# Linear attention and co-attention of a four-layer decoder: the output products of a batch placed in the round of the next batch

**Trace summary.** One profiled execution on the slowest core, in us unless ns is written; L12 is line 12 of the kernel. 1 busy time (PEld: TensorE's weight loads), 2 busy tenths in 40 slices (PEclk: granted clock), 3 DMA queues, 4 the chain that ended last, 5 costly groups with the idle time before them and its releaser, 6 DMA issues. The chain is left out here.

```text
span 2369.5 us, 37661 instructions
## 1 busy us (share of the span) xinstructions
PE 2107.8 (89%) x12788; PEld 1466.2 (62%) x12788; DVE 1673.9 (71%) x3561; ACT 1216.1 (51%) x2586; POOL 1148.7 (48%) x1343
## 2 busy tenths in 40 slices
PE   6999789667899997759999999999999986979889
PEld 3666557556588875545666666666666644647666
DVE  5778777654788884667777777777766665379578
ACT  6888645322466654535445454444444443444455
POOL 5332027101499981137676766667665623004255
PEclk8999979866999998979999999999999997989899
DMA  1000006000566630022343333343443341000085
GB/s 50 2 2 2 7 21 155 8 6 22 125 153 157 155 83 24 1 70 59 96 101 76 99 84 95 79 108 79 92 92 78 73 89 43 8 1 1 14 201 125
DMA packets 65048, 161.92 MB, mean 68 GB/s; under 512 B 8139, under 2 KB 19147, under 8 KB 57560
## 3 DMA queue, kind: packets, MB, share of 16 engines
q1 hardware_dynamic: 64856, 159.50, 28.9%
HBM read 156.46 MB, written 3.01 MB: 67 GB/s over the span
## 5 line engine op out<-in xcount | busy, mean ns | idle before, releaser
L2636 PE MATMUL bank<-l2h_og,l2h_wo 128*128 128x512 f32 x512 | 260.4, 593 | 1.6 <-DVE LNT L2897 1.6
L2746 ACT ACTIVATE l2h_pr<-twin,l2h_nmx 128x512 f32<-128x512 f32 x256 | 176.0, 688 | 150.5 <-PE bank L2625 104.9
L2738 ACT ACTIVATE l2h_prT<-bank 128x512 f32<-128x512 f32 x256 | 151.9, 593 | 194.6 <-PE bank L2625 194.6
L1215 POOL TENSOR_TENSOR l1m_hid_lo<-l1m_hid,l1m_hid_hi 128x512 fp32r<-128x512 f32 x128 | 210.3, 1663 | 46.0 <-ACT l1m_hid_hi L1142 45.6
L2900 DVE TENSOR_REDUCE l2h_nmx<-twin 128x2 f32<-128x1024 f32 x128 | 156.1, 1220 | 90.7 <-PE twin L2614 90.6
L2975 POOL TENSOR_TENSOR l2h_vs<-l2h_vg 128x256 f32<-128x256 f32 x256 | 192.9, 754 | 19.9 <-DVE l2h_vg L2873 19.9
L2873 DVE TENSOR_TENSOR l2h_vg<-bank,l2h_gv 128x512 f32<-128x512 f32 x256 | 174.9, 683 | 34.2 <-POOL l2h_vs L2975 20.9
L2885 DVE TENSOR_TENSOR l2h_og<-bank,l2h_gt 128x512 f32<-128x512 f32 x256 | 173.1, 680 | 3.8 <-PE bank L2636 2.7
L2970 POOL TENSOR_TENSOR l2h_plain<-l2h_plain,l2h_rotated 128x512 f32<-128x512 f32 x64 | 82.6, 1291 | 169.5 <-DVE l2h_rotated L2866 169.5
L2625 PE MATMUL bank<-ident,l2h_pr 128*128 128x128 f32 x1024 | 160.8, 279 | 0.0
L2625 PEld LDWEIGHTS bank<-ident,l2h_pr 128*128 128x128 f32 x1024 | 116.7, 140 | 66.9 <-issue 43.4
(11 more groups left out here) (625 smaller groups left out, 5823.3 us busy)
## 6 DMA issues: line engine op xcount, KB each, us to landing
l2h_gt<-l2m_gate_rows SPq DMA_DIRECT2D x128, 512.0 KB, 7.3
l1m_c<-l1m_weights SPq DMA_DIRECT2D x62, 512.0 KB, 6.5
l3m_c<-l3m_weights SPq DMA_DIRECT2D x30, 512.0 KB, 6.6
l0m_c<-l0m_weights SPq DMA_DIRECT2D x14, 512.0 KB, 6.8
l1m_w<-in_l1m_pairs SPq DMA_DIRECT2D x32, 192.0 KB, 6.5
l2h_fresh<-in_l2m_wqkv SPq DMA_DIRECT2D x8, 768.0 KB, 4.2
l2h_wo<-in_l2m_wo SPq DMA_DIRECT2D x8, 512.0 KB, 3.9
l0m_w<-in_l0m_pairs SPq DMA_DIRECT2D x8, 192.0 KB, 5.3
```

Of the source, the lines that this page charges most:

```text
L1215: nc.gpsimd.tensor_tensor(hid_lo[:, h % RING, :], hid[:, h % HELD, :], hid_hi[:, h % RING, :], ALU.subtract)\
L2636: nc.tensor.matmul(ybank[:, :], wo[s][:, e, :], og[:, e % 4, :], start=(e == 0), stop=(e == E - 1))\
L2738: nc.scalar.activation(prT[:, j // 2 % 2, h, :, j % 2 * P:(j % 2 + 1) * P], tbank[:, :].rearrange("p (c q) -> p c q", c=TPB), ACT.Copy).th ...
L2746: nc.scalar.activation(pr[:, h, :], sbank[:, h, :], ACT.Exp, bias=nmx[:, k % 2, h:h + 1], accum_out=rs[:, g % 2, t, h:h + 1]).then_inc(exp ...
```

**Old kernel.**

- time, median of 3 runs: 2374.95 us (2374.86 to 2377.97)
- profiled execution: 2371.28 us, span 2369.5 us
- linear attention, 440 to 498 us: TensorE / VectorE / ScalarE busy, granted clock: 36.77 / 30.41 / 12.15 us of 58, 0.71
- co-attention, 507 to 562 us (the last batch ends after it, near 570): 43.17 / 27.10 / 9.12 us of 55, 0.72
- GpSimd in both stretches: 0.00 us
- whole span: PE / DVE / ACT / POOL busy: 89% / 71% / 51% / 48%

**Computes.**

```python
def _L1_attn_ref(x, wq, wk, wv, wo, bo):
    NUM_HEADS = 16
    EPS = 1e-06

    def _split_heads(t, h):
        b, s, d = t.shape
        return t.reshape(b, s, h, d // h).transpose(0, 2, 1, 3)
    h = NUM_HEADS
    q = _split_heads(x @ wq.T, h)
    k = _split_heads(x @ wk.T, h)
    v = _split_heads(x @ wv.T, h)
    qf = jax.nn.elu(q) + 1.0
    kf = jax.nn.elu(k) + 1.0
    k_sum = jnp.sum(kf, axis=-2)
    denom = jnp.sum(qf * k_sum[:, :, None, :], axis=-1, keepdims=True) + EPS
    kv = jnp.einsum('bhsd,bhse->bhde', kf, v)
    q_kv = jnp.einsum('bhsd,bhde->bhse', qf, kv)
    out = q_kv / denom
    b, _, s, dh = out.shape
    out = out.transpose(0, 2, 1, 3).reshape(b, s, h * dh)
    return out @ wo.T + bo

def _L1_xattn_ref(encoder_hc, decoder_hq, w_sim, b_sim, W_qv, b_qv):
    d = encoder_hc.shape[-1]
    w1, w2, w3 = (w_sim[:d], w_sim[d:2 * d], w_sim[2 * d:])
    Sim = (encoder_hc @ w1)[:, :, None] + (decoder_hq @ w2)[:, None, :] + jnp.einsum('bid,bjd->bij', encoder_hc * w3, decoder_hq) + b_sim[0]
    A = jax.nn.softmax(Sim, axis=2)
    hq_hat = jnp.einsum('bij,bjd->bid', A, decoder_hq)
    Batt = jax.nn.softmax(jnp.max(Sim, axis=2), axis=1)
    hc_bar = jnp.einsum('bi,bid->bd', Batt, encoder_hc)[:, None, :]
    hc_hat = jnp.broadcast_to(hc_bar, encoder_hc.shape)
    feats = jnp.concatenate([encoder_hc, hq_hat, encoder_hc * hq_hat, encoder_hc * hc_hat], axis=-1)
    hcq = feats @ W_qv + b_qv
    return hcq

...
    x = x + _L1_attn_ref(_layernorm(x, axis=-1), L1_attn_wq, L1_attn_wk, L1_attn_wv, L1_attn_wo, L1_attn_bo)
    x = x + _L1_xattn_ref(_layernorm(x, axis=-1), ctx_1024, L1_xattn_w_sim, L1_xattn_b_sim, L1_xattn_W_qv, L1_xattn_b_qv)
```

**Modification.** In both loops there is one round more, and the last part of a batch's work is done in the round of the next batch: in linear attention the transposes of y, their copy, the product with wo, the addition and the statistics; in co-attention the weighted sum of tokens (into bank 7), the output products, the addition and the statistics. In co-attention the products of a batch with hq and ehq also come ahead of those with w14, the waits that guarded a buffer by the order of the round become waits of their own, the small product for drow moves from bank 0 to bank 7 so that the first similarities need not wait for it, and the bias is added by GpSimd. Linear attention keeps its bias on VectorE. Lines of context and the lists of semaphore names are cut:

```diff
--- before.py
+++ after.py
@@ -1445,11 +1445,12 @@
...
                 exponentials(0)
-                for b in range(B):
+                for b in range(B + 1):
+                    if b:
+                        act.wait_ge(y_turned, b)
+                        nc.scalar.activation(yT[:, :], T.bank[6][:, :], ACT.Copy).then_inc(yT_ready, 1)
                     if b + 1 < B:
                         exponentials(b + 1)
-                    act.wait_ge(y_turned, b + 1)
-                    nc.scalar.activation(yT[:, :], T.bank[6][:, :], ACT.Copy).then_inc(yT_ready, 1)
                 roots_next(nc, T)
@@ -1465,30 +1466,36 @@
...
                 project(0)
-                for b in range(B):
-                    pe.wait_ge(features, b + 1)
-                    for t in range(TPB):
-                        last = nc.tensor.matmul(T.bank[3][:, 0:D + 1], kf[:, b % 2, t, :], v[:, b % 2, t, :], start=(t == 0),
-                                                stop=(t == TPB - 1))
-                    last.then_inc(kv_done, 1)
+                for b in range(B + 1):
+                    if b < B:
+                        pe.wait_ge(features, b + 1)
+                        for t in range(TPB):
+                            last = nc.tensor.matmul(T.bank[3][:, 0:D + 1], kf[:, b % 2, t, :], v[:, b % 2, t, :], start=(t == 0),
+                                                    stop=(t == TPB - 1))
+                        last.then_inc(kv_done, 1)
                     if b + 1 < B:
                         project(b + 1)
-                    pe.wait_ge(kv_ready, b + 1)
-                    for t in range(TPB):
-                        last = nc.tensor.matmul(o_psum[t // 2][:, t % 2, :], qf[:, b % 2, t * P:(t + 1) * P], kv[:, :],
-                                                start=True, stop=True)
-                    last.then_inc(out_done, 1)
-                    pe.wait_ge(y_ready, b + 1)
-                    for t in range(TPB):
-                        last = nc.tensor.transpose(T.bank[6][:, t * P:(t + 1) * P], y[:, t, :], T.ident[:, :])
-                    last.then_inc(y_turned, 1)
-                    pe.wait_ge(yT_ready, b + 1)
                     if b:
-                        pe.wait_ge(added, b)
-                    for t in range(TPB):
-                        last = nc.tensor.matmul(T.bank[7][:, t * D:(t + 1) * D], yT[:, t * P:(t + 1) * P], wo[:, :],
-                                                start=True, stop=True)
-                    last.then_inc(proj_done, 1)
+                        pe.wait_ge(y_ready, b)
+                        if b >= 2:
+                            pe.wait_ge(yT_ready, b - 1)
+                        for t in range(TPB):
+                            last = nc.tensor.transpose(T.bank[6][:, t * P:(t + 1) * P], y[:, t, :], T.ident[:, :])
+                        last.then_inc(y_turned, 1)
+                    if b < B:
+                        pe.wait_ge(kv_ready, b + 1)
+                        for t in range(TPB):
+                            last = nc.tensor.matmul(o_psum[t // 2][:, t % 2, :], qf[:, b % 2, t * P:(t + 1) * P], kv[:, :],
+                                                    start=True, stop=True)
+                        last.then_inc(out_done, 1)
+                    if b:
+                        pe.wait_ge(yT_ready, b)
+                        if b >= 2:
+                            pe.wait_ge(added, b - 1)
+                        for t in range(TPB):
+                            last = nc.tensor.matmul(T.bank[7][:, t * D:(t + 1) * D], yT[:, t * P:(t + 1) * P], wo[:, :],
+                                                    start=True, stop=True)
+                        last.then_inc(proj_done, 1)
@@ -1510,6 +1517,14 @@
...
                     last.then_inc(features, 1)
+                def close(b):
+                    dve.wait_ge(proj_done, b + 1)
+                    x = T.X[:, b * TPB:(b + 1) * TPB, :]
+                    nc.vector.tensor_tensor(x, x, T.bank[7][:, :].rearrange("p (t c) -> p t c", t=TPB), ALU.add)\
+                        .then_inc(added, 1)
+                    dve.wait_ge(added, b + 1)
+                    token_stats(nc, T, link, T.X[:, :, :], batch_tiles(b))
                 nc.vector.memset(v[:, :, :, :], 1.0).then_inc(ones, 1)
@@ -1540,12 +1555,9 @@
...
                         make_features(b + 1)
-                    dve.wait_ge(proj_done, b + 1)
-                    x = T.X[:, b * TPB:(b + 1) * TPB, :]
-                    nc.vector.tensor_tensor(x, x, T.bank[7][:, :].rearrange("p (t c) -> p t c", t=TPB), ALU.add)\
-                        .then_inc(added, 1)
-                    dve.wait_ge(added, b + 1)
-                    token_stats(nc, T, link, T.X[:, :, :], batch_tiles(b))
+                    if b:
+                        close(b - 1)
+                close(B - 1)
@@ -1573,20 +1585,17 @@
...
         loaded, prepared, drow_done, drow_ready, sim_done, centred, expd, normal, turned, prT_ready, hq_done, hq_ready, \
...
-            hq_taken = (st.sem(n) for n in names)
+            biased = (st.sem(n) for n in names)
         loads = [(cols[:, :], A["l1c_cols"]), (w[:, :, :], A["l1c_w"]), (bias[:, :], A["l1c_bias"])]
...
             def _(pe):
-                pe.wait_ge(prepared, 1)
-                nc.tensor.matmul(T.bank[0][:, 0:B * L], w2[:, :], T.CTXT[:, :], start=True, stop=True).then_inc(drow_done, 1)
-                pe.wait_ge(drow_ready, 1)
                 def similarities(b):
                     if b >= 2:
@@ -1594,44 +1603,75 @@
...
                     last.then_inc(sim_done, 1)
-                similarities(0)
-                for b in range(B):
-                    if b + 1 < B:
-                        similarities(b + 1)
+                def attend(b):
+                    pe.wait_ge(normal, b + 1)
                     if b:
-                        pe.wait_ge(added, b)
-                    pe.wait_ge(normal, b + 1)
+                        pe.wait_ge(prT_ready, b)
                     for t in range(TPB):
...
                     last.then_inc(turned, 1)
+                    if b:
+                        pe.wait_ge(row_exp, b)
                     for t in range(TPB):
...
                     pe.wait_ge(prT_ready, b + 1)
+                    if b:
+                        pe.wait_ge(hq_ready, b)
                     nc.tensor.matmul(T.bank[3][:, :], T.CTX[:, b, :], prT[:, b % 2, :], start=True, stop=True).then_inc(hq_done, 1)
-                    pe.wait_ge(row_ready, b + 1)
-                    for t in range(TPB):
-                        last = nc.tensor.matmul(T.bank[5][:, t:t + 1], row[0:1, b % 2, t * P:(t + 1) * P],
-                                                T.ident[0:1, 0:1], start=True, stop=True)
-                    last.then_inc(col_done, 1)
+                def answer(b):
                     pe.wait_ge(col_ready, b + 1)
+                    if b:
+                        pe.wait_ge(w_ready, b)
+                    else:
+                        pe.wait_ge(drow_ready, 1)
                     for t in range(TPB):
...
                     last.then_inc(hc_done, 1)
+                    pe.wait_ge(hq_ready, b + 1)
+                    if b:
+                        pe.wait_ge(added, b)
+                    for t in range(TPB):
+                        cut = slice(t * P, (t + 1) * P)
+                        o = T.bank[6][:, t * D:(t + 1) * D]
+                        nc.tensor.matmul(o, hq[:, b % 2, cut], w[:, 1, :], start=(t == 0), stop=False)
+                        nc.tensor.matmul(o, ehq[:, b % 2, cut], w[:, 2, :], start=False, stop=False)
                     pe.wait_ge(w_ready, b + 1)
-                    pe.wait_ge(hq_ready, b + 1)
                     for t in range(TPB):
                         n = b * TPB + t
-                        cut = slice(t * P, (t + 1) * P)
-                        o = T.bank[6][:, t * D:(t + 1) * D]
-                        nc.tensor.matmul(o, T.LNT[:, n * P:(n + 1) * P], w14[:, b, :], start=True, stop=False)
-                        nc.tensor.matmul(o, hq[:, b % 2, cut], w[:, 1, :], start=False, stop=False)
-                        last = nc.tensor.matmul(o, ehq[:, b % 2, cut], w[:, 2, :], start=False, stop=True)
+                        last = nc.tensor.matmul(T.bank[6][:, t * D:(t + 1) * D], T.LNT[:, n * P:(n + 1) * P], w14[:, b, :], start=False,
+                                                stop=(t == TPB - 1))
                     last.then_inc(out_done, 1)
+                def columns(b):
+                    pe.wait_ge(row_ready, b + 1)
+                    if b:
+                        pe.wait_ge(col_ready, b)
+                    for t in range(TPB):
+                        last = nc.tensor.matmul(T.bank[5][:, t:t + 1], row[0:1, b % 2, t * P:(t + 1) * P],
+                                                T.ident[0:1, 0:1], start=True, stop=True)
+                    last.then_inc(col_done, 1)
+                pe.wait_ge(prepared, 1)
```

(45 more changed lines are left out.)

**Effect.** The kernel needs nearly the same time, 0.49% less.

| | before | after |
|---|---|---|
| time, median (range), runs | 2375.65 us (2374.86 to 2380.48), 6 | 2366.05 us (2359.34 to 2368.24), 6 |
| profiled execution, span | 2371.28 us, 2369.5 us | 2365.29 us, 2363.5 us |
| ratio of the times | | 0.9951, 95% interval 0.9936 to 0.9967 |

The change makes the kernel faster by 9.6 us in the medians, 11.6 us by the ratio of the times (7.8 to 15.2 by its interval). 2355 us were forecast, with 2349 to 2362 as the range; the time lies 4 us above that range, and the gain in the medians is half of what was forecast.

A forecast was written before the change was run, and what follows sets the result against it. Waits between TensorE and VectorE, with no engine full, were taken to bound both stages. Linear attention's 4 us and co-attention's 17 made 21 off 2374.95, less 1 for clock and handshakes: 2355 us, between 2349 and 2362.

The forecast's parts named there:

- a ring of waits between TensorE and VectorE: Both changed stages: no engine is full, and waits from TensorE to VectorE and back set their time.
- The rounds of co-attention: Co-attention: rounds fall from 13.70 us to 8.5 to 9, giving 4.7 us each in three rounds, 14 together.
- the high clock: Co-attention's new rounds: TensorE, with hardly a gap, runs at full clock; were it low in part, nearer 14 us gained.
- the last batch's products: Co-attention, last batch: 1 us gained in its products.
- the 1.5 us in which the next batch's products stood behind the output product: Linear attention: 1.5 us a batch saved in three rounds, about 0.4 given back; 4 us with the last round's earlier start.
- an earlier start in the last round: Linear attention, last round: it starts earlier, a part of the 4 us gain forecast for that stage.
- The bias on GpSimd: Co-attention's start: 2.29 us of VectorE's work goes to GpSimd, where nothing waits for it soon; 2 us gained.
- its slower case: Whole kernel 2385 us: TensorE's clock stays low, GpSimd's addition delays the first softmax 4 us, linear attention gains nothing; slower: 0.02.
- What a stage loses in time the kernel should lose too: Whole kernel: a barrier and a layer norm bound both stages, so their 21 us should come off its time, less 1.
- clock and handshakes: Whole kernel: an allowance of 1 us taken off the 21 us gain.

The follow-up runs named there:

- the first set: The first measurement of the changed kernel against the kernel before, six runs each: 2366.05 us against 2375.65, ratio 0.9951.
- the second set: The changed kernel run once more with no edit, 6 runs, against the kernel before: 2361.53 us, ratio 0.9940.

**Why the prediction was wrong.**

2355 us were forecast, 20 less than before and between 2349 and 2362. The kernel took 2366.05 us, 9.6 less. Two steps failed: moving the bias to GpSimd lost time in place of winning it, and what the two changed stages won in their traces did not all come out in the kernel's time.

**The cause of the gain.** The kernel went from 2375.65 to 2366.05 us because the output products and the addition of a batch are now done while VectorE and ScalarE do the softmaxes and features of the next batch, and no longer in a ring of waits between TensorE and VectorE. The main part is in co-attention. A round there took 13.7 us, 5 of them VectorE's wait for the output products; with the products in the next batch's round, rounds take 10.1 and 7.8 us. Cut behind co-attention, the changed kernel takes 559.38 us and that of before 577.11, so the change is worth 17.7 us where it acts. In the traces it is 18.4: 6.5 in linear attention and 11.9 in co-attention. The new order of the products within a batch was not tried alone.

**The rounds of co-attention: near in size, with the clock taken too high.** Forecast were 14 us from three rounds, since TensorE's own work at the high clock would set a round of 8.5 to 9 us, and 1 from the last batch's products. The three rounds, from the first transposes to those of the last batch, took 42.4 us before (513.27 to 555.69) and take 27.2 now (514.94 to 542.12), 15.2 less. That TensorE's work sets a round came true: it is busy in 9.90 of 10.08 us and in 7.36 of 7.84. That it runs at the high clock did not, at first: the three rounds had granted clocks of 0.50, 0.83 and 1.00. With the bias put back on VectorE, the same second round had 0.57 and took 13.55 us. The sum came out partly by luck, as the first round, which now has no output products, gave more (15.05 to 9.26 us) than the one of 13.70 on which the forecast was built. The last batch gave nothing: it took 14.9 us before and takes 15.5 now. From the first transposes to the next stage's first load it is 14.6 us less in all.

**Linear attention: the gap closed, the last round's gain not shown.** The forecast was 4 us, from the 1.5 us in which the next batch's products stood behind the output product, and an earlier start in the last round. That gap is now 0.05 us. From the first key-value products to those of the last batch it took 32.9 to 33.3 us in three executions of the unchanged stage and takes 29.7 to 30.3 in five of the changed one, about 3 less. What follows them took 13.0 us twice and 10.9 once before and takes 11.0 to 12.0 now, so an earlier end of the last round is not shown. Of the 6.5 us between the first two traces, 1.7 more is the level of the clock at which the first projection happened to run, and 2.0 lie in that last part, where the unchanged kernel moved by as much: its last output products took 2.29 us in one execution and 1.25 in another. With linear attention alone changed, the stage took 57.9 us; the unchanged stage took 63.2 in two executions and 59.7 in a third.

**The bias on GpSimd: wrong, and the step that failed inside the stage.** It was to give 2 us, as "nothing waits for it soon". Nothing waits for the bias, but VectorE was held by it: its first scaling, 0.44 us before, took 4.65 us and ended 0.2 us behind GpSimd's 4.49 us addition, and all of the stage waits for this scaling. The first transposes came 18.0 us after the stage's first load, against 15.3 before; 13.3 had been forecast. With the bias put back on VectorE, and nothing else changed, the scaling took 0.44 us, the transposes came at 13.4 us and the stage took 57.3 us in place of 60.7. So the start could be had 2 us earlier, but by letting the first similarities go without a wait until VectorE, behind the bias, has read the small product for drow; moving the bias cost 4.6 us at the start. Of these 3.4 are left at the stage's end, as the clock took another course in that trace: its three rounds took 2.8 us more (0.57 and not 0.83 in the second) and its last batch 1.6 less (1.00 and not 0.89). The forecast had this effect only in its slower case, as 4 us behind the first softmax, and at a small chance. The Trainium skill (SBUF — State Buffer, "SBUF: two separate sides") says that GpSimd and some VectorE operations share a pair of ports under "an exclusive lock, not a bandwidth split". The trace agrees as far as it goes: the scaling ended only when the addition had, at ten times its own length, and by an estimate from its 0.44 us an even split would have let it end after about 0.9. But it ended 0.18 us behind the addition, less than its own 0.44.

**"What a stage loses in time the kernel should lose too": wrong in this pair, open in the mean.** The forecast allowed 1 us for clock and handshakes. In the first pair of traces the untouched stages took 12.4 us more. 5.4 of that lay ahead of both changed stages, so the change can't have caused it: a second execution of the changed kernel did without them. 2.0 of the 5.4 were there within the first 105 us, from an unknown cause; 1.7 more came over a fall of TensorE's clock (from 230 to 240 us its granted clock was 0.70 in one execution and 1.00 in the other). Behind co-attention 7.0 us were lost, 3.0 in the expert attention and 2.9 in the last stage. The first trace of before has the shortest times of all six whole traces in both (935.0 us against 937.9 to 942.9, and 151.1 against 153.0 to 155.9). One stretch of the expert attention had a granted clock of 0.91 in it, 0.67 in the changed kernel, and 0.76 when the unchanged kernel was profiled once more. The stages behind took 1798.9, 1804.4 and 1808.0 us behind the old co-attention and 1805.9, 1805.9 and 1810.7 behind the new one: the means are 3.7 us apart, the values of either kind spread over 5 to 9. So part of the loss is a comparison with a lucky execution. That some of it is systematic is possible and not shown. By the ratios the whole kernel gained 11.6 us (7.8 to 15.2) in the first set and 14.3 (10.7 to 17.8) in the second, against 17.1 in the cut pair; by the medians 9.6 and 16.9 against 17.7. The Trainium skill (TensorE: Matmul & The Clock Gate, "What's actually happening") calls the number of products that run at the low level run-variable. The traces agree: the first two products of the same unchanged stage took 2.04 us in one execution and 1.10 in another.

**The sum.** Of 21 us forecast for the two stages the traces show 18.4: 4.7 too few in the start of co-attention (2 to be won, 2.7 lost), 0.4 too few in the rest of it, and 2.5 more than forecast in linear attention, which the clock can account for. The median time shows 9.6, where 1 less than 21 had been forecast. The range of 13 us was too narrow for that: twelve executions of the changed kernel, over both sets, spread over 10 us by themselves (2358.72 to 2368.70), around a mean of 2364.1. In the second set the same kernel had a median of 2361.53 us, inside the range, so by how much the time misses it is partly chance.

**What to carry to other kernels.**

Where a round ends in products, an addition and statistics that the next batch doesn't need, put them into the next batch's round: it took 3.6 and 5.9 us off rounds of 13.7 here. The wait ahead of the addition, 5 us, gave the size beforehand, but the clock decided what came of it: at a low granted clock one new round took 13.55 us. Before work goes to GpSimd because it is idle, look at what VectorE does in the same microseconds, and at whether that is at the head of a chain; an addition that VectorE does in 2.3 us behind a wait was dearer on GpSimd than in place. When a gain is under one per cent, as here, measure it where it acts (a cut kernel, or stage lengths in several traces), and judge a forecast for the whole kernel against how much the untouched stages move by themselves.

**What the runs showed of the hardware.**

- A one-operand scaling of 128x308 on VectorE took 4.65 us in place of 0.44 beside a 128x2048 addition on GpSimd that started 0.02 us earlier; it did so alike in three traces (it started at 503.64 us in the first, at 498.24 in the second and at 495.82 in the cut kernel). With the addition on VectorE it took 0.44.
- GpSimd's addition of 128x2048 took 4.49 us, VectorE's 2.29.
- The clock's course is not noise all the way: two executions of the changed kernel that entered linear attention 5.4 us apart took 1923.3 and 1923.4 us from there to the end, stage for stage alike. Unchanged stages repeated some lengths to a tenth of a us: 63.2 us in two of three traces (59.7 in the third), 72.6 in two of four (74.2 and 74.6 in the others).
- One and the same round of co-attention took 13.55 us at a granted clock of 0.57 and 10.08 at 0.83, with TensorE busy in 13.55 and 9.90 us of it; the next round took 7.84 us at 1.00.
